# A selective-scan step on Trainium2: the second half of dt·x·B kept in PSUM and scanned first

## The diff under test

`u` holds one half. The product for half 0 goes into `u`, and the product for half 1 is written over the broadcast B in its PSUM bank. The scan of half 1 goes first and reads that bank; the scan of half 0 follows and reads `u`. TensorE's next broadcast into the bank waits for the first scan of the step instead of the second multiply. ScalarE writes the decays in the order 1, 0. The y sum on GpSimd keeps its two halves. A setup buffer that lay in `u` moves to `full`.

```diff
-        u = sb("u", [P, KD, CH])
+        u = sb("u", [P, CH])
...
-        aw_tmp = u[:, :, :].rearrange("p k c -> p (k c)").rearrange("p (t d) -> p t d", t=NT)
+        aw_tmp = full[:, 0:2, :].rearrange("p k c -> p (k c)").rearrange("p (t d) -> p t d", t=NT)
...
                 if prev % 2:
                     wait(pe, s_hc, NS * c + prev // 2 + 1)
                 else:
-                    wait(pe, s_dbx, 2 * NS * c + 2 * (prev // 2) + 2)
+                    wait(pe, s_scan, 2 * NS * c + 2 * (prev // 2) + 1)
                 M(bcp[i % 3][:], sel[:, j * NS + n:j * NS + n + 1].to_broadcast([P, P]), bcs[:, c, :],
                   start=True, stop=True).then_inc(s_bb, 1)
...
                 for nn in decays_at(sc, n):
-                    for k in range(KD):
+                    for k in (1, 0):
                         decay(sc, nn, k)
...
-                    for k in range(KD):
-                        wait(v, s_scan, base - 1 + k)
-                        V_.tensor_tensor(u[:, k, :], dtx[:, k, :], bcp[(2 * n) % 3][:], ALU.mult).then_inc(s_dbx, 1)
-                for k in range(KD):
+                    b_bank = bcp[(2 * n) % 3]
+                    wait(v, s_scan, base)
+                    V_.tensor_tensor(u[:], dtx[:, 0, :], b_bank[:], ALU.mult).then_inc(s_dbx, 1)
+                    V_.tensor_tensor(b_bank[:], dtx[:, 1, :], b_bank[:], ALU.mult).then_inc(s_dbx, 1)
+                for step, k in enumerate((1, 0)):
...
                         v.wait_ge(s_dA[k], NS * sc + n + 1)
                         v.wait_ge(s_dbx, base + k + 1)
-                        V_.tensor_tensor_scan(place[:, k, :], place[:, k, :], u[:, k, :],
+                        V_.tensor_tensor_scan(place[:, k, :], place[:, k, :], b_bank[:] if k else u[:],
                                               0.0 if sc == 0 else state[:, n, k:k + 1], ALU.mult, ALU.add).then_inc(s_scan, 1)
```

More of the change, by code:

```diff
@@ L1459, in _ @@
                         v.wait_ge(s_aw, 6)
-                    for k in range(KD):
-                        wait(v, s_scan, base - 1 + k)
-                        V_.tensor_tensor(u[:, k, :], dtx[:, k, :], bcp[(2 * n) % 3][:], ALU.mult).then_inc(s_dbx, 1)
-                for k in range(KD):
+                    b_bank = bcp[(2 * n) % 3]
[3 more added lines that the diff above has]
+                for step, k in enumerate((1, 0)):
                     if b == 0 and n == 3:
-                        input_low(b, k)
-                    if k == 1:
+                        input_low(b, step)
+                    if step == 1:
                         if b == 0 and n == 1:
@@ L1475, in _ @@
                         v.wait_ge(s_dbx, base + k + 1)
-                        V_.tensor_tensor_scan(place[:, k, :], place[:, k, :], u[:, k, :],
+                        V_.tensor_tensor_scan(place[:, k, :], place[:, k, :], b_bank[:] if k else u[:],
                                               0.0 if sc == 0 else state[:, n, k:k + 1], ALU.mult, ALU.add).then_inc(s_scan, 1)
-                    take_at(m, q, 2 * k + 1)
-                    if m is not None and q < 3 and k == 1:
+                    take_at(m, q, 2 * step + 1)
+                    if m is not None and q < 3 and step == 1:
                         router(m, q)
```

## The computation

```python
dt = jax.nn.softplus(x_conv @ W_dt + b_dt)
A = -jnp.exp(A_log)

def step(h, inp):                    # over 1024 tokens
    xt, dtt, Bt, Ct = inp
    dA = jnp.exp(dtt[:, :, None] * A)
    h = h * dA + (dtt * xt)[:, :, None] * Bt[:, None, :]
    y = jnp.einsum('bdn,bn->bd', h, Ct) + xt * D
    return (h, y)
```

## The kernel as it stood

| What | Value |
|---|---|
| time, median of 3 runs | 497.34 us (496.78 to 499.66) |
| time of the profiled execution | 496.99 us |
| its span on the slowest core (core 0) | 494.9 us |
| spans of the eight cores | 485.7 to 494.9 us |
| VectorE busy | 370.0 us, 75% |
| TensorE matmuls busy | 358.7 us, 72% |
| ScalarE busy | 244.6 us, 49% |
| GpSimd busy | 233.9 us, 47% |

### Its profile

One profiled execution on the slowest core, in us unless ns is written; L12 is line 12 of the kernel. 1 busy time (PEld: TensorE's weight loads), 2 busy tenths in 40 slices (PEclk: granted clock), 3 DMA queues, 4 the chain that ended last, 5 costly groups with the idle time before them and its releaser, 6 DMA issues.

```text
span 494.9 us, 5646 instructions; the slowest of 8 cores (485.7 to 494.9 us)
## 1 busy us (share of the span) xinstructions
PE 358.7 (72%) x1879; PEld 236.6 (48%) x1896; DVE 370.0 (75%) x537; ACT 244.6 (49%) x395; POOL 233.9 (47%) x205
## 2 busy tenths in 40 slices
PE   0939474536756667587467989888767889999995
PEld 0725353423545426465233737354545557576573
DVE  2355999999999999999997899999593352223235
ACT  1452950542884469523636667653222482625432
POOL 2002624375666566667278368497254141303113
PEclk9998877767987879599797999999896999999998
DMA  6892121121212110020000000000000000000001
GB/s 174 241 157 7 44 85 42 42 85 40 88 43 71 58 44 0 1 85 0 1 0 0 3 0 1 1 1 1 1 1 0 1 18 27 0 2 1 0 1 42
DMA packets 22904, 17.46 MB, mean 35 GB/s; under 512 B 9686, under 2 KB 20060, under 8 KB 22876
## 3 DMA queue, kind: packets, MB, share of 16 engines
q1 hardware_dynamic: 20700, 15.01, 11.3%
q10 hardware_dynamic: 2176, 2.10, 1.6%
HBM read 16.05 MB, written 1.05 MB: 35 GB/s over the span
## 4 chain that ended last, share of the span: by engine, by line
PE 24%; DVE 18%; issue 8%; POOL 4%; ACT 4%; DVEq 0%; ACTq 0%; POOLq 0%
PE hp L758 8%; PE ep L777 8%; DVE ring L1476 5%; PE ep L781 4%; POOL hid L497 2%; ACT hid L1029 2%; DVE st_b L1119 2%; DVE u L1462 1%; PE misc L681 1%; POOL y L565 1%; DVE ring L1488 1%; DVE na L1369 1%; DVE y L1340 1%; PE bcp L802 1%; DVE res L1308 1%
## 5 line engine op out<-in xcount | busy, mean ns | idle before, releaser
L497 POOL TENSOR_TENSOR hid<-full,hid 128x512 f16<-128x512 f32 x40 | 51.2, 1295 | 72.4 <-ACT hid L1029 72.4
L1028 ACT ACTIVATE full<-hp,b 128x512 f32<-128x512 f32 x64 | 44.0, 688 | 81.2 <-PE hp L758 64.8
L565 POOL TENSOR_TENSOR y<-y,ring 128x512 f32<-128x512 f32 x29 | 37.3, 1287 | 83.4 <-DVE ring L1476 83.4
L777 PE MATMUL ep<-weh,hid 128*128 128x256 f16 x192 | 46.9, 282 | 9.6 <-DVE na L1369 9.4
L561 POOL TENSOR_TENSOR y<-y,ring 128x512 f32<-128x512 f32 x29 | 48.7, 1678 | 10.1 <-DVE ring L1488 9.6
L1476 DVE TENSOR_TENSOR_SCAN ring<-ring,state,u 128x512 f32<-128x512 f32 x32 | 49.8, 1561 | 0.0
L657 PE MATMUL bcp<-bcs,sel 128*128 128x512 bf16 x47 | 20.2, 447 | 40.1 <-DVE u L1462 21.8
L1352 DVE TENSOR_TENSOR hid<-full,hid 128x512 f16<-128x512 f32 x24 | 18.7, 778 | 39.7 <-ACT hid L1029 39.7
L758 PE MATMUL hp<-xnh,w1h 128*128 128x512 f16 x128 | 39.7, 392 | 11.3 <-ACT hid L1029 10.6
L777 PE MATMUL ep<-wel,hid 128*128 128x256 f16 x192 | 46.7, 281 | 0.0
L1476 DVE TENSOR_TENSOR_SCAN ring<-ring,u 128x512 f32<-128x512 f32 x32 | 46.0, 1477 | 0.0
(11 more groups left out here) (256 smaller groups left out, 810.6 us busy)
## 6 DMA issues: line engine op xcount, KB each, us to landing
xr<-in_L_ffn_ew_dram SPq DMA_DIRECT2D x12, 512.0 KB, 3.5
xr<-in_L_ffn_aw_dram SPq DMA_DIRECT2D x4, 512.0 KB, 7.1
xin<-in_L_attn_x_dram SPq DMA_DIRECT2D x2, 512.0 KB, 4.4
ring<-in_L_wmod_dram SPq DMA_DIRECT2D x1, 1024.0 KB, 12.2
xr<-in_L_attn_x_dram SPq DMA_DIRECT2D x2, 512.0 KB, 3.8
out_dram<-ring SPq DMA_DIRECT2D x8, 128.0 KB, 1.7
hid<-in_L_ffn_gens_dram ACTq DMA_DIRECT2D x2, 256.0 KB, 4.7
hid<-in_gens_t_dram ACTq DMA_DIRECT2D x2, 256.0 KB, 7.3
```

The source lines that it names most:

```text
L497: G.tensor_tensor(hidl[:, h // ME % 2, h % ME, :], full[:, h % FULL, :], hidh[:, h // ME % 2, h % ME, :], ALU.subtract).then_inc(s_hlo_p, 1)
L565: G.tensor_tensor(y[:, 1, :], y[:, 1, :], ring[:, PLACE[sc][n], 1, :], ALU.add).then_inc(s_y, 1)
L777: M(bank, hs(hidh, kk), wpart[:, w0 + kk, :], start=(kk == 0 and wpart is hi_w), stop=False)
L1028: A(full[:, h % FULL, :], hp[h % 2][:], ACT.Gelu, bias=b1[:, h:h + 1], scale=1.0 / WS)
```

## A guess before measuring

VectorE was taken to set the pace in the two chunks of scan steps, stretched by sharing SBUF with GpSimd. 9 to 12 us gained less 3 to 5 us hand-over gave net 6 to 7 us: 490.5 us, range 483 to 498.

## On the chip

The edit saved 1.0% of the run time.

Over nine runs each, taken side by side, the changed kernel takes 493.51 us (median; 488.14 to 507.31) and the kernel before 496.78 us: ratio 0.9899, 95% interval 0.9854 to 0.9944, about 5 us less (0.0101 × 496.78). Runs with a disturbed die are left out of the ratios.

What follows compares the result with a forecast made beforehand.

Steps and rivals of the forecast that it cites:

- The cause: In the scan steps: the first scan of each pair, reading PSUM, escapes SBUF contention; about 9 to 12 us leave VectorE.
- the 9 to 12 us that the prediction named: Time expected to leave VectorE in the scan steps, as the scan reading PSUM behaves like the steady multiplies.
- some 17: Microseconds of scan time in the kernel before put down to VectorE and GpSimd sharing SBUF.
- the PSUM scan being the first one: In each step, the scan reading PSUM is the one beside which the first y add runs; no separate size.
- The hand-over: First scan needs the multiply straight before it: overlap lost, wait added, 0.1 to 0.15 us a step, 3 to 5 us.
- The net: Over the two chunks of scan steps: 6 to 7 us gained, nearly all on the path, giving 490.5 us.
- GpSimd gains too: In the scan steps, GpSimd also gains once one scan of each pair reads PSUM; no size given.
- The way in which it could have been slower: Second chunk: later C broadcast holds TensorE's queue, at most 19 us, realistic 503 us; slower by over 1% 0.11.

Runs made afterwards that it cites:

- 4 us in the second: Repeat comparison of the changed kernel against the kernel before, both unedited: 495.74 against 498.35 us, ratio 0.9921 (0.9888 to 0.9955).

## Looking back

### Why the prediction was right, and where its terms were off

**The cause, forecast and shown.** In the kernel before, both scans of a step took all their tensors from SBUF, beside GpSimd's own work there. One scan of each pair now reads its second operand from PSUM, and such a scan no longer waits for GpSimd. The durations of the 64 scans add up to 85.0 us instead of 97.2 us in the first profile of each kernel; on cores with a like TensorE clock the scans lost about 11 us (97.2 to 86.2 us, and 96.4 to 85.0 us at a lower clock), inside the 9 to 12 us that the prediction named. The PSUM scans hold 1220 to 1222 ns in the first 16 of the 32 steps, while scans with all tensors in SBUF had gone up to 3081 ns before. Taking the shortest scan of each kind as the floor, contention was 18.9 us before (97.2 − 32 × 1.193 − 32 × 1.253; the prediction reckoned some 17) and is 5.9 us now (21.7 + 23.4 − 16 × 1.198 − 16 × 1.253), all in the scans that still read SBUF. With the PSUM product alone, in the old order, the kernel took 0.9908 of the time before and the scans 83.6 to 86.2 us; with the new order alone, both products in SBUF, it was 1.0098 and the scans stayed at 97.0 to 97.6 us. So the operand's place does it and the order does not. The prediction also counted on the PSUM scan being the first one, beside which GpSimd adds the first half to `y`: for the scans that made no difference, as they fell as far where it went second.

The Trainium skill states this in "SBUF — State Buffer", section "Who interferes with whom": a VectorE instruction with two SBUF inputs contends with a GpSimd instruction that reads SBUF, one with at most one SBUF input (and outside the two-port modes) does not, and of two that contend the one that starts first has the shared ports for its whole instruction, while the other is blocked. The trace agrees. Beside a PSUM scan a GpSimd subtraction took 2.12 us; between two SBUF scans of the kernel before it took 3.05 us. An SBUF scan that began 0.93 us before that subtraction's end took 2.01 us instead of 1.20. And all 21 scans of the kernel before that took over 1.35 us on core 0 ended 1.08 to 1.09 us after the end of a GpSimd instruction, however long they had waited.

**The hand-over, forecast and too small.** The prediction gave the first scan's new dependence on the multiply straight before it 0.1 to 0.15 us a step, 3 to 5 us in all. It measures 0.2 us: in a quiet step the first scan starts 1.40 us after the first multiply, 1.19 before, and over the 32 steps this time grew from 38.9 to 45.0 us, by 6.1 us. The overlap that went was some 0.08 us, and the wait that came, from the multiply's end to the scan's start, is 0.11 us; the prediction had allowed 0.02 to 0.07 us for the second. Not all of it reaches the time: in the kernel with only the new order the first 16 steps (chunk 1) grew by 2.6 us and the other 16 (chunk 2) by about 0.6 us, where VectorE's wait for a ScalarE activation became 1.5 us shorter. The time grew by 1%, 4.9 us, with an interval from 3.2 to 6.6 us.

**The net, forecast 6 to 7 us, "nearly all on the path".** By the two terms as measured at a like clock it is about 11 − 6 = 5 us. The 32 scan steps lost 5.5 us on cores with a mean TensorE clock of 0.90 or more in chunk 2 (277.3 to 271.8 us) and about 4 us on cores at 0.79, and the time about 5 us in the first comparison and 4 us in the second. The forecast of 490.5 us was 3 us low against the measured 493.51 us. The term that missed is the hand-over, 1.1 to 3.1 us larger than forecast, which is as much as the net fell short by (1 to 3 us); the direction and the mechanism held.

**GpSimd gains too: yes.** GpSimd's add of the first half to `y` fell from 1678 to 1510 ns on average, its median from 1707 to 1313 ns, and GpSimd's busy time by 13.5 us. Of that 4.9 us are this add; 5.1 us are the hidden-layer products that GpSimd forms beside it. What this alone is worth was not measured.

**The way in which it could have been slower: it did not happen.** The prediction feared that the C broadcast, now released by the first scan, would hold up TensorE's queue in chunk 2. With that later release alone put into the kernel before, the ratio was 1.0023 (0.9993 to 1.0052). The fear was sound one scan further: where the PSUM scan goes second and the bank is held until then, TensorE waited 10.1 us before that broadcast in chunk 2 against 3.9 us in the changed kernel, and chunk 2 gained nothing at the higher clock (131.1 to 132.4 us, before 131.5 to 132.4), though chunk 1 gained 5.2 us. The changed kernel, which differs from that one in the order and so in the scan that frees the bank, takes 128.2 us there. So the new order pays some 3 us in chunk 1 and gets them back in chunk 2, where the shorter TensorE wait is the difference that the traces show.

**What stays open.** How much of the hand-over could be hidden in chunk 2. With the hand-over taken out (the multiply that the PSUM scan needs went first, and the other one read C in place of B), chunk 1 fell by 3 us more, but the multiply that read C waited for the C broadcast in chunk 2, and the total was 0.9915 of the time before, no better than the changed kernel. Open too is whether the change makes the lower TensorE clock more frequent. It costs chunk 2 some 4 to 6 us in either kernel; a mean clock of 0.83 to 0.87 was seen on 48 of 64 cores of the changed kernel and 38 of 88 of the kernel before in one comparison, and on 22 of 56 of the changed kernel in the other.

### What to carry to other kernels

Where VectorE and GpSimd both work on SBUF, compare the minimum and the maximum of each VectorE group: instructions with an operand in PSUM that hold to a few ns, beside others that double, show contention, and writing an intermediate over a PSUM bank that was at hand took most of it away here. Before putting a result straight into the next instruction of the same engine, price the lost overlap (0.2 us a step here) and look at who waits for the bank that is now held longer. Judge a gain of 1% on eight cores from stage lengths at equal granted clock, not from the span of one profile.

### What the runs showed of the hardware

TensorE's granted clock holds at 0.81 over long stretches, between its two levels of 1.2 and 2.4 GHz. In the two first profiles TensorE is as busy, with about as many matmuls, in one stretch of each, yet at 1.00 in the kernel before and at 0.81 in the changed one (core 0 of each; stretch, length, busy us, matmuls, clock, DMA share, GB/s):

```profile
276.00:288.00 12.00, 11.95 (x82) 1.00 0.01 3
```

```profile
264.00:276.00 12.00, 11.91 (x84) 0.81 0.01 2
```

Kernels with and without the change show both values in different runs, and it came by pairs of neighbouring cores: in the second profile of the kernel before, cores 6 and 7 had a mean of 0.77 and 0.78 in chunk 2, the second 16 scan steps, cores 4 and 5 of the same die 0.95. The Trainium skill, "TensorE: Matmul & The Clock Gate", Part 1, tells of a peak-current limit that takes a whole die to 13/16 of 2.4 GHz, 1.95 GHz. The 0.81 of these rows agrees with the level; the extent does not, and here the measurement decides.
